# A graph layer's edge sums: both tiles of a pair in windows of 14 nodes, in two halves of a bank

## The chip, the cores and the metric

One core of a Trainium2 chip runs the kernel. The metric is the device time of one launch in microseconds (us); less is better. Three runs of the kernel before gave 643.05 (median), from 641.34 to 643.47.

## The reference

A layer of a graph network with typed edges and typed nodes: 3125 nodes of 128 features, 50000 edges sorted by the node they point to (`dst`), 16 edge types, 8 node types.

```python
h = jnp.maximum(_layernorm(x, axis=-1), 0.0)
hW = jnp.einsum('nd,tdf->tnf', h, W_edge) + b_edge[:, None, :]
msg = hW[etypes, src]
seg = dst * T + etypes
counts = segment_sum(ones, seg, num_segments=N * T)
msg = msg / counts[seg][:, None]
agg = segment_sum(msg, dst, num_segments=N)
hN = jnp.einsum('nd,tdf->tnf', h, W_node) + b_node[:, None, :]
out = hN[ntypes, jnp.arange(N)] + agg
return x + relu(out)
```

So for each node and edge type the mean of `h[src]` over the node's edges of that type is needed, and then one 128x128 matrix for each type.

## The kernel before

The edges are cut into 391 tiles of 128, two tiles make a pair, eight pairs make a group (`PPB`); in step with a group goes one block of 128 nodes (25 blocks). Three pairs (`LATE`) come first, then six rounds of 32 pairs (`BODY`), then a last pair of one tile. Each engine has its own program, and within an engine the order is the order of the code, with semaphores between engines.

POOL builds one gather a tile (L494: `indirect_dma_start` of 128 rows of `h`, as two fp16 parts, from a table in HBM into `G`). It may be twelve pairs ahead (`SLOTS`) and waits for the count `pair_mm` of pairs that PE has summed. The second tile of every eighth pair is not gathered: PE picks it with one-hots (L294, "fetch") that DVE compares (L285), and ACT copies it into `G` (L301).

DVE writes one-hots for a pair (`onehot`, L1068): row e of a tile's one-hot has a 1 in the column (edge type, node minus the first node of the pair). Sorted edges keep these nodes close together: 16 types x 24 nodes (`W`) = 384 columns for the second tile, 16 x 14 (`W0`) = 224 for the first, whose nodes begin where the pair's do. One-hots are written three pairs ahead of their use. PE multiplies `G` by them (`sums`, L776 to L796): per pair two matmuls of 384 columns and two of 224, one for each fp16 part, all four summed in one window of a PSUM bank. Four banks (`acc`) go round between pairs and quarters (`bank_of`), and `wait_bank` makes PE wait until DVE has taken out what the bank held four users before.

DVE adds the window of a pair to `S` (`add`, L1079), a ring of 4 x 128 nodes by 16 types, at a register offset, the pair's first node modulo 512. The offsets come from `windows` (L470): one load on DVE's queue takes up to four values from the row `ring_i`, once for four pairs. At the end of a round, `wrap` (L1120) adds what lies behind the ring's end to its start, and a memset (L1156) clears it.

In steps 0 to 3 of a group, the block of the group before is divided by its counts, a quarter (four types) at a time: PE spreads the inverse counts into a bank (L427), DVE multiplies `S` by it (`dve_quarter`, L453), PE multiplies the result by the edge matrices (L376); the node part (L347, L358, L360) and the finish (L461) follow. ACT clears the block of `S` again (L339). On DVE's program a step of a pair is: in steps 0 and 4 the load of offsets, in steps 0 to 3 a quarter, the one-hots of the pair three ahead, in steps 5 to 7 a fetch compare, and the add. On PE's a step is: in steps 0 to 3 the spread of a quarter, the sums, and then in steps 0 to 2 a part of the fetch, in step 3 the node part of the output, in steps 4 and 5 the edge matrices.

Between pairs 0 and 13 the edges are also counted (L772 on PE, L1039 and L1048 on DVE), and DVE inverts the counts (L1095 to L1114).

Before all this, PE broadcasts the row of the pairs' first nodes to all partitions; DVE subtracts it from `dst` and tests that every tile fits its window. The flag of this test chooses between this path and a general one (`Else`).

Of the kernel before, what the change touches and what calls it, by code (L numbers as in the profile page):

```python
# [25 lines left out]
def gnn_layer(nc, x, src, dst, etype, ntype, w_edge, b_edge, w_node, b_node, out):  # L26
# [4 lines left out]
    P = 128  # L31
# [9 lines left out]
    W = 24  # L41
    W0 = 14
# [5 lines left out]
    assert PAIRS - LATE - ITERS * BODY == 1 and NB == 4 * ITERS + 1 and R * W <= 512  # L48
# [9 lines left out]
    PER = BODY + 2  # L58
# [18 lines left out]
    with ctx:  # L77
# [42 lines left out]
        base_i = sb("base_i", [1, TC // 2], I32)  # L120
        ring_i = sb("ring_i", [1, TC // 2], I32)
# [614 lines left out]
        def _(pe):  # L736
# [8 lines left out]
            nc.tensor.matmul(acc[3][:, 0:TC // 2], ones[0:1, :], dst_t[0:1, 0:TC:2],  # L745
# [15 lines left out]
            with pe.If(bad < 1):  # L761
# [114 lines left out]
        def _(dve):  # L876
# [80 lines left out]
            for c in range(4):  # L957
# [4 lines left out]
            base_b = acc[3][:, 0:TC // 2]  # L962
            own(nc.vector.tensor_tensor(rel[:, :].rearrange("p (j a) -> p j a", a=2),
                                        dst_t[:, :].rearrange("p (j a) -> p j a", a=2),
                                        base_b[:, :].unsqueeze(2).to_broadcast([P, TC // 2, 2]), ALU.subtract))
# [285 lines left out]
```

## Time and profile before

| | before |
|---|---|
| median of three runs | 643.05 us |
| the profiled execution | 643.09 us, of which 641.2 are the span |
| mean granted clock of TensorE | 0.84 |
| PE busy | 485.8 us (76%), 3216 matmuls |
| DVE busy | 365.6 us (57%) |
| POOL busy | 377.1 us (59%) |
| ACT busy | 172.3 us (27%) |

The span is the time between the first and last instruction that the profiler saw. A busy share is a mean over stages: preparation until some 65 us, counting until 97, the inverse counts until 118, then the groups of pairs until the gathers end at about 603, and the rest without gathers. "PEclk" is the clock that TensorE was granted, 1.00 being 2.4 GHz and 0.50 being 1.2 GHz. "remote" and "issue" as what ended a wait mean that the profile shows no event of this core that ended it.

### The profile page before, as it was taken

How to read it: one execution, taken by the hardware profiler on the slowest of the kernel's cores; microseconds unless marked ns; L12 is line 12 of the kernel's file. 1: busy time of each engine (PE TensorE's matmuls, PEld its weight loads, DVE VectorE, ACT ScalarE, POOL GpSimd, SP SyncE). 2: the span in 40 equal slices, each digit the busy share in tenths (PEclk: the TensorE clock that was granted, in tenths of full speed). 3: DMA queues.
4: the chain of work that ended last, by engine and by line, in shares of the span. 5: the costliest groups of instructions: out<-in, count | busy, mean ns of one | idle time of the engine just before them, and what ended most of it. 6: DMA issues, size and time to landing. Idle time of an engine off the chain costs nothing.

```text
span 641.2 us, 9954 instructions
## 1 busy us (share of the span) xinstructions
PE 485.8 (76%) x3216; PEld 358.8 (56%) x3216; DVE 365.6 (57%) x986; ACT 172.3 (27%) x401; POOL 377.1 (59%) x385
## 2 busy tenths in 40 slices
PE   0241995789787978798978878888779788779797
PEld 0130782556655756565756656566457656647575
DVE  6931659666446555664745655565457446547553
ACT  2900227133123222312313231232223123123220
POOL 8176335666666667666666756666666666566300
PEclk9755556889789889878977987989898797889899
DMA  5531012222122112121211211211221111112100
GB/s 145 170 90 49 26 27 51 68 56 54 47 52 52 46 52 58 45 53 46 55 51 50 52 45 50 55 52 47 55 54 50 51 51 50 47 48 52 31 6 13
DMA packets 29088, 34.49 MB, mean 54 GB/s; under 512 B 7039, under 2 KB 22587, under 8 KB 28990
## 3 DMA queue, kind: packets, MB, share of 16 engines
q0 software_dynamic: 11776, 24.14, 14.8%
q1 hardware_dynamic: 15962, 8.96, 5.3%
q10 hardware_dynamic: 1296, 0.71, 0.4%
q8 instruction: 29, 0.48, 0.3%
q14 instruction: 25, 0.20, 0.1%
HBM read 30.03 MB, written 3.75 MB: 53 GB/s over the span
## 4 chain that ended last, share of the span: by engine, by line
PE 59%; issue 15%; DVE 13%; another core or an unknown queue 7%; DVEq 2%; DMA 2%; ACT 1%; SPq 1%; ACTq 0%
PE acc L789 17%; PE out_ps L376 15%; PE out_ps L358 8%; PE misc L294 5%; DVE S L1079 5%; PE acc L427 3%; DVE oh L1068 3%; PE node_ps L772 2%; PE node_ps L347 2%; PE misc L772 2%; PE out_ps L360 2%; DVEq L470 2%; DMA xs<-in_x_dram 1%; DVE union_c L285 1%
## 5 line engine op out<-in xcount | busy, mean ns | idle before, releaser
L494 POOL DMA_INDIRECT G<-h_table,src_t x368 | 363.5, 988 | 225.4 <-issue 96.9
L789 PE MATMUL acc<-oh,G 128*128 128x224 f16 (+1 forms) x782 | 153.0, 324 | 25.3 <-DVE S L1079 16.7
L1079 DVE TENSOR_TENSOR S<-S,acc 128x384 f32 x196 | 107.4, 548 | 104.2 <-remote 51.6
L376 PE MATMUL out_ps<-w_all,union_a 128*128 128x128 f32 (+1 forms) x768 | 119.9, 311 | 23.7 <-issue 23.4
L453 DVE TENSOR_TENSOR union_a<-S,acc 128x512 f32<-128x512 f32 (+1 forms) x100 | 67.0, 675 | 114.9 <-remote 88.2
L376 PEld LDWEIGHTS out_ps<-w_all,union_a 128*128 128x128 f32 (+1 forms) x768 | 110.9, 222 | 29.5 <-issue 28.9
L789 PEld LDWEIGHTS acc<-oh,G 128*128 128x128 f16 x782 | 72.5, 105 | 97.3 <-issue 67.8
L1068 DVE TENSOR_SCALAR oh<-iota,seg 128x384 f16<-128x384 f16 (+1 forms) x395 | 102.7, 317 | 4.0 <-issue 3.7
L294 PE MATMUL misc<-hh,union_c 128*128 128x256 f16 x575 | 81.5, 289 | 0.6 <-issue 0.4
L358 PE MATMUL out_ps<-w_all,hN 128*128 128x128 f32 (+1 forms) x384 | 59.0, 303 | 12.6 <-issue 12.0
L294 PEld LDWEIGHTS misc<-hh,union_c 128*128 128x128 f16 x575 | 59.4, 104 | 9.5 <-issue 1.3
L358 PEld LDWEIGHTS out_ps<-w_all,hN 128*128 128x128 f32 (+1 forms) x384 | 53.5, 213 | 14.8 <-issue 14.3
L322 ACT ACTIVATE dg<-id,wmask 128x128 f16<-128x128 f16 x200 | 60.8, 388 | 0.0
L301 ACT ACTIVATE G<-misc 128x256 f16<-128x256 f32 x23 | 8.8, 383 | 188.3 <-remote 175.4
L427 PE MATMUL acc<-union_b,ones_b 3*128 3x512 bf16 x100 | 38.9, 395 | 26.2 <-DVE union_a L453 13.8
L339 ACT ACTIVATE S<-zcol 128x2048 f32<-128x2048 f32 x23 | 43.9, 1909 | 31.1 <-DVE union_a L453 21.6
L329 ACT ACTIVATE bs<-bsel 40x128 f32<-40x128 f32 x25 | 7.7, 309 | 163.0 <-PE node_ps L347 96.5
L285 DVE TENSOR_TENSOR union_c<-src_r,union_d 128x1024 f16<-128x1024 f16 (+1 forms) x69 | 48.7, 706 | 2.4
L427 PEld LDWEIGHTS acc<-union_b,ones_b 3*128 3x128 bf16 x100 | 9.0, 91 | 48.5 <-issue 44.0
L347 PE MATMUL node_ps<-dg,hh 128*128 128x512 f16 x100 | 27.4, 398 | 7.0 <-ACT dg L322 7.0
L330 ACT ACTIVATE hN<-node_ps 128x1024 f32<-128x1024 f32 x25 | 25.0, 1000 | 0.0
L772 PE MATMUL misc<-union_c 128*16 128x44 f16 x140 | 13.1, 255 | 12.6 <-DVE union_c L1039 6.8
(112 smaller groups left out, 237.5 us busy)
## 6 DMA issues: line engine op xcount, KB each, us to landing
G<-h_table,src_t POOLq DMA_INDIRECT x368
h_table<-hh SPq DMA_DIRECT2D x5, 320.0 KB, 2.6
out_dram<-os SPq DMA_DIRECT2D x24, 64.0 KB
src_row<-in_src_dram SPq DMA_DIRECT2D x23, 64.0 KB
xs<-in_x_dram SPq DMA_DIRECT2D x4, 320.0 KB, 5.4
w_all<-in_L_gnn_W_node_dram SPq DMA_DIRECT2D x1, 512.0 KB
piece_table<-rc_p SPq DMA_DIRECT2D x1, 300.0 KB
union_b<-piece_table SPq DMA_DIRECT2D x12, 24.0 KB
```

The source lines that it names most:

```text
L285: nc.vector.tensor_tensor(fetch[:, first:end, :], src_r16[:, p:p + 1, :].to_broadcast([P, end - first, P]), node_of[:, first:end, :], ALU. ...
L294: last = nc.tensor.matmul(misc[:, 0:2 * D], fetch[:, k, :], hh[:, k, :], start=(k == 0), stop=(k == NB - 1))
L322: last = nc.scalar.activation(dg[:, p, k, :], id16[:, :], ACT.Copy, scale=wmask[:, bass.ds(b, 1), k])
L339: nc.scalar.activation(S[:, :, r * P:(r + 1) * P], zeros3, ACT.Copy).then_inc(zeroed, 1)
L358: nc.tensor.matmul(into[0:rows, 0:D], hN[:, p, k, 0:rows], w_all[:, R + k, :], start=(k == 0), stop=False)
L376: last = nc.tensor.matmul(into[0:rows, 0:D], Sn[:, p, t, 0:rows], w_all[:, t, :], start=False, stop=(t == R - 1))
L427: nc.tensor.matmul(bank_of(user)[:, 0:QT * P], ones_b[0:PIECES, :], pieces[:, m % 2, c0:c0 + QT * P], start=True, stop=True).then_inc(spre ...
L453: nc.vector.tensor_tensor(Sn[:, b % 2, types, 0:rows], S[:, types, r * P:r * P + rows], bank_of(user)[:, :].rearrange("p (t n) -> p t n", ...
L494: nc.gpsimd.indirect_dma_start(out=G[:, slot, :], out_offset=None, in_=h_table[:, :], in_offset=bass.IndirectOffsetOnAxis(ap=index, axis=0 ...
L789: last = nc.tensor.matmul(window[:, :, 0:w], G[:, 2 * g_slot + a, part * D:(part + 1) * D], oh[:, o, a, 0:R * w].rearrange("p (t n) -> p t ...
L1068: last = nc.vector.tensor_scalar(oh[:, o, a, 0:width], iota_w[:, 0:width], cols[:, a:a + 1], None, ALU.is_equal)
L1079: nc.vector.tensor_tensor(span, span, window[:, :, 0:w], ALU.add).then_inc(s_add, 1)
```

## The change

Both tiles of a pair now have windows of 14 nodes, and each tile's window begins at its own first edge. A pair has four matmuls of 224 columns: the first tile's two sum into the first half of the pair's bank (columns 0 to 223), the second's into the second half (224 to 447). DVE adds the halves one behind the other, each at its own offset in `S`, with the second tile's one-hot between the two adds; the second add waits until the first has been counted in `s_add`. The row of first edges has an entry for every tile, not every pair, so `windows` loads eight offsets for four pairs, as two loads. On PE the waits for one-hot and bank come ahead, and each tile's gather is waited for just ahead of its matmuls. The wrap and the memset are 14 nodes wide. The broadcast row, the subtraction and the tests in the preparation are twice as wide, and `seg` is written by one instruction in place of two.

```diff
-    W = 24
-    W0 = 14
+    W = 14
...
-    PER = BODY + 2
+    PER = 2 * BODY + 2
...
         def added_upto(pair):
 
             if pair < LATE:
-                return pair + 1
+                return 2 * (pair + 1)
             i, u = (pair - LATE) // BODY, (pair - LATE) % BODY
-            return LATE + i * PER + u + 1 - (1 if pair == PAIRS - 1 else 0)
+            return 2 * LATE + i * PER + 2 * (u + 1) - (2 if pair == PAIRS - 1 else 0)
+
+        def tile_window(pair, a):
+
+            half = bank_of(("pair", pair))[:, a * R * W:(a + 1) * R * W]
+            return half.rearrange("p (t n) -> p t n", n=W)
...
-            nc.tensor.matmul(acc[3][:, 0:TC // 2], ones[0:1, :], dst_t[0:1, 0:TC:2],
+            nc.tensor.matmul(acc[3][:, 0:TC], ones[0:1, :], dst_t[0:1, :],
...
                 def sums(pair, o):
 
+                    pe.wait_ge(oh_ready, pair + 1)
+                    wait_bank(pe, ("pair", pair))
                     for a in tiles_of(pair):
                         if not is_fetched(pair, a):
                             wait_landed(pe, gathers_upto(pair, a))
-                    pe.wait_ge(oh_ready, pair + 1)
-                    wait_bank(pe, ("pair", pair))
-                    window = bank_of(("pair", pair))[:, 0:R * W].rearrange("p (t n) -> p t n", n=W)
-                    g_slot = slot_of(pair)
-                    wide = len(tiles_of(pair)) - 1
-                    for a, w in ((1, W), (0, W0))[1 - wide:]:
                         for part in range(2):
-                            last = nc.tensor.matmul(window[:, :, 0:w],
-                                                    G[:, 2 * g_slot + a, part * D:(part + 1) * D],
-                                                    oh[:, o, a, 0:R * w].rearrange("p (t n) -> p t n", n=w),
-                                                    start=(a == wide and part == 0), stop=(a == 0 and part == 1))
+                            last = nc.tensor.matmul(tile_window(pair, a),
+                                                    G[:, 2 * slot_of(pair) + a, part * D:(part + 1) * D],
+                                                    oh[:, o, a, :].rearrange("p (t n) -> p t n", n=W),
+                                                    start=(part == 0), stop=(part == 1))
                     last.then_inc(pair_mm, 1)
...
-                def onehot(o, cols, tiles=2):
-
-                    for a, width in ((0, R * W0), (1, R * W))[0:tiles]:
-                        last = nc.vector.tensor_scalar(oh[:, o, a, 0:width], iota_w[:, 0:width], cols[:, a:a + 1],
-                                                       None, ALU.is_equal)
-                    last.then_inc(oh_ready, 1)
-
-                def add(pair, at, adds):
-
-                    dve.wait_ge(pair_mm, BODY + pair + 1)
+                def onehot(o, cols, a, tiles=2):
+                    if a < tiles:
+                        last = nc.vector.tensor_scalar(oh[:, o, a, :], iota_w, cols[:, a:a + 1], None, ALU.is_equal)
+                        if a == tiles - 1:
+                            last.then_inc(oh_ready, 1)
+
+                def add(pair, a, at, adds):
+
+                    if a == 0:
+                        dve.wait_ge(pair_mm, BODY + pair + 1)
                     dve.wait_ge(s_add, adds)
-                    w = W if len(tiles_of(pair)) == 2 else W0
-                    span = S[:, :, bass.ds(at, w)]
-                    window = bank_of(("pair", pair))[:, 0:R * W].rearrange("p (t n) -> p t n", n=W)
-                    nc.vector.tensor_tensor(span, span, window[:, :, 0:w], ALU.add).then_inc(s_add, 1)
+                    span = S[:, :, bass.ds(at, W)]
+                    nc.vector.tensor_tensor(span, span, tile_window(pair, a), ALU.add).then_inc(s_add, 1)
                 dve.wait_ge(seg_ready, 1)
-                onehot(1, seg[:, 0:2])
-                onehot(2, seg[:, 2:4])
-                onehot(3, seg[:, 4:6])
-                at = windows(ring_i, 0, LATE, DVE)
+                for a in range(2):
+                    onehot(1, seg[:, 0:2], a)
+                    onehot(2, seg[:, 2:4], a)
+                    onehot(3, seg[:, 4:6], a)
+                at = windows(ring_i, 0, 2 * LATE, DVE)
...
-                    onehot(j, seg[:, 2 * ahead:2 * ahead + 2])
-                    add(j, at[j], j)
+                    for a in range(2):
+                        onehot(j, seg[:, 2 * ahead:2 * ahead + 2], a)
+                        add(j, a, at[2 * j + a], 2 * j + a)
...
-                            at = windows(ring_i, LATE + i * BODY + u, 4, DVE)
+                            at = windows(ring_i, 2 * pair, 8, DVE)
...
-                        onehot((u + 3) % 4, seg[:, 2 * ahead:2 * ahead + 2], len(tiles_of(ahead)) if ahead < PAIRS else 2)
+                        ahead_tiles = len(tiles_of(ahead)) if ahead < PAIRS else 2
+                        onehot((u + 3) % 4, seg[:, 2 * ahead:2 * ahead + 2], 0, ahead_tiles)
                         if v in (5, 6, 7) and b < NB - 2:
                             if v == 5 and b == 0:
                                 dve.wait_ge(count_set, 2)
                             dve_fetch(dve, b, b % 2, b // 2, v - 5)
-                        add(pair, at[u % 4], n0 + done)
-                        done += 1
+                        add(pair, 0, at[2 * (u % 4)], n0 + done)
+                        onehot((u + 3) % 4, seg[:, 2 * ahead:2 * ahead + 2], 1, ahead_tiles)
+                        add(pair, 1, at[2 * (u % 4) + 1], n0 + done + 1)
+                        done += 2
```

Below is DVE's program at the end of a round, before: the last pair's add, the wrap and the memset (in other groups these two are absent), the finish of a block, then the next group's load of offsets, first quarter, one-hots and add.

```order
L1079 ISA [waits s_add,pair_mm]
L1079 TENSOR_TENSOR S<-S,acc 128x16x24
L1120 TENSOR_TENSOR S<-S 128x16x24 [waits s_add,zeroed]
L1156 MEMSET S 128x16x24 [waits s_add]
L461 SCALAR_TENSOR_TENSOR os<-out_ps,xs 128x128 [waits os_free,out_mm]
L470 TENSOR_LOAD ring_i
L453 TENSOR_TENSOR union_a<-S,acc 128x512 [waits spread,s_add,zeroed,out_mm]
L1068 TENSOR_SCALAR oh<-iota,seg 128x224
L1068 TENSOR_SCALAR oh<-iota,seg 128x384
L1079 ISA [waits s_add,pair_mm]
L1079 TENSOR_TENSOR S<-S,acc 128x16x24
```

The same place of the changed kernel, from the last pair's first add on (L1063 are the one-hots, L1073 the adds, L474 the loads, L457 the quarter).

```order
L1073 TENSOR_TENSOR S<-S,acc 128x16x14
L1063 TENSOR_SCALAR oh<-iota,seg 128x224
L1073 ISA [waits s_add]
L1073 TENSOR_TENSOR S<-S,acc 128x16x14
L1116 TENSOR_TENSOR S<-S 128x16x14 [waits s_add,zeroed]
L1155 MEMSET S 128x16x14 [waits s_add]
L465 SCALAR_TENSOR_TENSOR os<-out_ps,xs 128x128 [waits os_free,out_mm]
L474 TENSOR_LOAD ring_i x2
L457 TENSOR_TENSOR union_a<-S,acc 128x512 [waits spread,s_add,zeroed,out_mm]
L1063 TENSOR_SCALAR oh<-iota,seg 128x224
L1073 ISA [waits s_add,pair_mm]
L1073 TENSOR_TENSOR S<-S,acc 128x16x14
```

A second one-hot and a second add with a wait of its own stand behind the first add, and two loads stand ahead of the quarter where one stood. One-hots are now on both sides of the first add, in place of both ahead of it.

PE's program in steps 1 and 2 of the second group, before: the sums of step 1, a part of the fetch (L294), the spread for step 2 (L427), the sums of step 2.

```order
L789 MATMUL acc<-oh,G 128x384 [waits oh_ready,s_add,landed1,landed0]
L789 MATMUL acc<-oh,G 128x384
L789 MATMUL acc<-oh,G 128x16x14 x2
L294 MATMUL misc<-hh,union_c 128x256 [waits fetch_oh]
L294 MATMUL misc<-hh,union_c 128x256 x7
L427 MATMUL acc<-union_b,ones_b 128x512 [waits s_add,piece_in0]
L789 MATMUL acc<-oh,G 128x384 [waits oh_ready,s_add,landed3,landed2]
```

The same place of the changed kernel (L431 is the spread, L293 the fetch).

```order
L789 MATMUL acc<-oh,G 128x224 [waits landed0,s_add,oh_ready]
L789 MATMUL acc<-oh,G 128x224
L789 MATMUL acc<-oh,G 128x224 [waits landed1]
L789 MATMUL acc<-oh,G 128x224
L293 MATMUL misc<-hh,union_c 128x256 [waits fetch_oh]
L293 MATMUL misc<-hh,union_c 128x256 x7
L431 MATMUL acc<-union_b,ones_b 128x512 [waits s_add,piece_in0]
L789 MATMUL acc<-oh,G 128x224 [waits landed2,s_add,oh_ready]
```

PE's instructions keep their number and order; the second tile's gather is waited for two matmuls later, and the wait for `s_add` counts two adds a pair.

## Rows read from the trace of the kernel before

**Rows 1.** The page: busy time of each engine, and the chain by engine.

```profile
PE 485.8 (76%) x3216; PEld 358.8 (56%) x3216; DVE 365.6 (57%) x986; ACT 172.3 (27%) x401; POOL 377.1 (59%) x385
...
PE 59%; issue 15%; DVE 13%; another core or an unknown queue 7%; DVEq 2%; DMA 2%; ACT 1%; SPq 1%; ACTq 0%
```

**Rows 2.** Busy time by stage: length, busy us, granted clock, DMA share, GB/s.

```profile
65.00:97.00 32.00, 31.54 (x330) 26.43 (x329) 19.32 (x63) 7.78 (x63) 11.53 (x12) 0.50 0.10 26
97.00:118.00 21.00, 10.73 (x49) 5.84 (x49) 18.23 (x31) 11.46 (x27) 13.38 (x12) 0.72 0.30 71
118.00:603.00 485.00, 395.18 (x2477) 289.37 (x2478) 274.71 (x718) 125.02 (x254) 313.19 (x321) 0.88 0.20 50
603.00:641.00 38.00, 34.11 (x255) 26.66 (x253) 20.13 (x53) 7.06 (x14) 0.40 (x1) 0.99 0.04 11
```

**Rows 3.** Lines by form: busy us, mean ns of one, idle before, its releasers.

```profile
L789 PE MATMUL acc<-oh,G 128*128 128x384 f16 x390 | 109.0, 365 | 24.2 <-DVE S L1079 16.7 <-issue 7.3
L1079 DVE TENSOR_TENSOR S<-S,acc 128x384 f32 x195 | 107.0, 549 | 104.0 <-remote 51.6 <-PE acc L789 47.9 <-issue 4.4
L789 PE MATMUL acc<-oh,G 128*128 128x224 f16 x392 | 78.1, 283 | 1.1 <-issue 0.9
L453 DVE TENSOR_TENSOR union_a<-S,acc 128x512 f32<-128x512 f32 x96 | 65.7, 687 | 114.7 <-remote 88.2 <-issue 12.3 <-PE acc L427 9.9
L1068 DVE TENSOR_SCALAR oh<-iota,seg 128x384 f16<-128x384 f16 x197 | 65.4, 332 | 0.1
L1068 DVE TENSOR_SCALAR oh<-iota,seg 128x224 f16<-128x224 f16 x198 | 59.7, 302 | 3.9 <-issue 3.7
L1079 DVE TENSOR_TENSOR S<-S,acc 128x224 f32 x1 | 0.4, 390 | 0.2 <-DVE S L1120 0.2
```

**Rows 4.** Waits: engine, what waits, for whom; us in all, times, longest us.

```profile
POOL G L494 <- issue: 96.9, 303, 1.7
DVE union_a L453 <- remote: 88.2, 22, 6.0
...
PE acc L789 <- DVE S L1079: 16.7, 16, 2.4
...
PE acc L427 <- DVE union_a L453: 13.8, 8, 2.3
...
PE acc L427 <- DVE S L1079: 6.9, 6, 2.6
```

**Rows 5.** Timeline of PE and DVE at one boundary of groups: start, us, instruction.

```profile
314.78 0.55 DVE L1079 TENSOR_TENSOR S<-S,acc 128x384 f32 x1
...
315.48 0.68 PE L789 MATMUL acc<-oh,G 128*128 128x384 f16 x4 [1.11 <-DVE S L1079]
...
315.70 0.69 DVE L453 TENSOR_TENSOR union_a<-S,acc 128x512 f32<-128x512 f32 x1 [0.17 <-issue]
...
316.73 0.55 DVE L1079 TENSOR_TENSOR S<-S,acc 128x384 f32 x1
...
317.38 0.69 DVE L453 TENSOR_TENSOR union_a<-S,acc 128x512 f32<-128x512 f32 x1
```

**Rows 6.** The loads of offsets on DVE's queue: ns, least/median/most.

```profile
L470 DVEq TENSOR_LOAD <-ring_i x50: 311/964/998, 35.9 to 625.3; - x50
```

**Rows 7.** Timeline of PE, POOL and DVE at the first pair.

```profile
41.15 1.20 PE L789 MATMUL acc<-oh,G 128*128 128x384 f16 x4
...
60.89 0.94 POOL L494 DMA_INDIRECT G<-h_table,src_t  x1 [0.30 <-issue]
...
65.27 0.56 DVE L1079 TENSOR_TENSOR S<-S,acc 128x384 f32 x1 [5.34 <-remote]
```

**Rows 8.** The chain that ended last, from 65 to 118 us: start, us.

```profile
67.36 1.13 PE acc L789 x4
...
97.38 0.43 DVEq L470
```

More of the change, by code:

```diff
@@ L47, in gnn_layer @@
     ITERS = (PAIRS - LATE) // BODY
-    assert PAIRS - LATE - ITERS * BODY == 1 and NB == 4 * ITERS + 1 and R * W <= 512
+    assert PAIRS - LATE - ITERS * BODY == 1 and NB == 4 * ITERS + 1 and 2 * R * W <= 512
     AHEAD = 128
@@ L119, in gnn_layer @@
         nviol = sb("nviol", [P, 2], F32)
-        base_i = sb("base_i", [1, TC // 2], I32)
-        ring_i = sb("ring_i", [1, TC // 2], I32)
+        base_i = sb("base_i", [1, TC], I32)
+        ring_i = sb("ring_i", [1, TC], I32)
         quad_i = sb("quad_i", [1, QUADS], I32)
@@ L961, in _ @@
             dve.wait_ge(base_bc, 1)
[L962 to L965, printed above, removed]
+            base_b = acc[3][:, 0:TC]
+            own(nc.vector.tensor_tensor(rel[:, :], dst_t[:, :], base_b, ALU.subtract))
             own(nc.vector.tensor_tensor(relq[:, :].rearrange("p (j a) -> p j a", a=4),
                                         dst_t[:, 0:4 * QUADS].rearrange("p (j a) -> p j a", a=4),
-                                        base_b[:, 0:2 * QUADS:2].unsqueeze(2).to_broadcast([P, QUADS, 4]),
+                                        base_b[:, 0:4 * QUADS:4].unsqueeze(2).to_broadcast([P, QUADS, 4]),
                                         ALU.subtract))
@@ L974, in _ @@
             V2 = V1 + 4 * QUADS
-            V3 = V2 + PAIRS
+            V3 = V2 + 2 * PAIRS
             V4 = V3 + QUADS - 2
             dve.wait_ge(consts, 6)
-            own(nc.vector.tensor_tensor(viol[:, V2:V3], base_b[:, 0:PAIRS], pair16[:, :], ALU.subtract))
-            own(nc.vector.tensor_copy(quad_f[:, :], base_b[:, 0:2 * QUADS:2]))
+            own(nc.vector.tensor_tensor(viol[:, V2:V3].rearrange("p (j a) -> p j a", a=2),
+                                        base_b[:, 0:2 * PAIRS].rearrange("p (j a) -> p j a", a=2),
+                                        pair16[:, :].unsqueeze(2).to_broadcast([P, PAIRS, 2]), ALU.subtract))
+            own(nc.vector.tensor_copy(quad_f[:, :], base_b[:, 0:4 * QUADS:4]))
             settle()
@@ L999, in _ @@
             nc.vector.tensor_copy(flag[:, :], misc[0:1, 256:257]).then_inc(flag_ready, 1)
-            own(nc.vector.tensor_copy(base_i[:, :], dst_t[0:1, 0:TC:2]))
+            own(nc.vector.tensor_copy(base_i[:, :], dst_t[0:1, :]))
             own(nc.vector.tensor_copy(quad_i[:, :], dst_t[0:1, 0:4 * QUADS:4]))
@@ L1004, in _ @@
             dve.wait_ge(et_out, 3)
-            own(nc.vector.scalar_tensor_tensor(seg[:, 0:TC:2], et_t[:, 0:TC:2], float(W0), rel[:, 0:TC:2],
-                                               ALU.mult, ALU.add))
-            settle()
-            nc.vector.scalar_tensor_tensor(seg[:, 1:TC:2], et_t[:, 1:TC:2], float(W), rel[:, 1:TC:2],
+            nc.vector.scalar_tensor_tensor(seg[:, :], et_t[:, :], float(W), rel[:, :],
                                            ALU.mult, ALU.add).then_inc(seg_ready, 1)
@@ L1123, in body @@
                 def body(i, first):
-                    n0 = LATE + i * PER
+                    n0 = 2 * LATE + i * PER
                     done = 0
@@ L1161, in body @@
                             dve_finish(dve, 0, 0)
-                    assert done == (PER if i < ITERS - 1 else BODY)
+                    assert done == (PER if i < ITERS - 1 else 2 * BODY)
                 body(0, True)
@@ L1165, in _ @@
                     body(i, False)
-                adds = LATE + (ITERS - 1) * PER + BODY
-                at = windows(ring_i, PAIRS - 1, 1, DVE)
+                adds = 2 * LATE + (ITERS - 1) * PER + 2 * BODY
+                at = windows(ring_i, 2 * PAIRS - 2, 1, DVE)
                 for q in range(4):
@@ L1170, in _ @@
                 wrap(NB - 2, adds)
-                add(PAIRS - 1, at[0], adds + 1)
+                add(PAIRS - 1, 0, at[0], adds + 1)
                 for q in range(4):
```

3 lines of the change are left out of this document (1 added, 2 removed).

## The prediction

> **What bounds the kernel now.** I read the page's busy line and chain first. PE is busy 76% of the span, POOL 59%, DVE 57%, and the chain that ended last is PE for 59%, "issue" 15%, DVE 13% [rows 1]. No engine is full, so I read busy time by stage [rows 2]. From 65 to 97 us PE is busy 31.54 of 32.00 at a granted clock of 0.50 (1.2 GHz): PE alone sets this stage. From 97 to 118 DVE is busy 18.23 of 21.00. From 118 to 603, where the groups of eight pairs run (22 of them, 22.0 us each), PE has 395.18 of 485.00, DVE 274.71, POOL 313.19. After 603 no gathers are left and PE has 34.11 of 38.00.
>
> What ends PE's waits in the long stage decides this case, so the table of waits comes next [rows 4]. `acc L789` waits for DVE's add 16 times, 16.7 us in all; the spread of a quarter waits for DVE 8 times with 13.8. The timeline at a boundary of groups shows such a place [rows 5]: the sums at 315.48 start when the add of 314.78 has ended. So PE, the busiest engine, is held back by DVE in about 16 of 22 groups, at the boundary.
>
> One thing the views do not explain. The first pair's matmuls run at 41.15, yet DVE's add of them starts at 65.27, "remote", after the gather of 60.89, the last before POOL stood [rows 7]. The same word ends 51.6 us of DVE's waits before adds and 88.2 before quarters [rows 3, 4]. While POOL builds gathers in a row, PE's work seems to be signalled late, whatever its size. I have no cause; I only keep it as stretches in which shorter matmuls give nothing: 51.6 + 88.2 = 139.8 us, 29% of 485, about two pairs of eight.
>
> **What the change does, part by part.** *PE.* Two matmuls of a pair go from 384 to 224 columns: 365 - 283 = 82 ns each [rows 3], 390 of them, 32.0 us if every one counts, 0 if PE waits anyway. In a group 16 x 0.082 = 1.31; with six pairs of eight counting, -0.98.
>
> *DVE's adds.* One add of 549 ns becomes two of 390 (the one add of 224 columns in the trace) [rows 3]: 195 x (780 - 549) = +45.0 us. The second waits for the first's signal; add to quarter takes 317.38 - 316.73 = 0.65, of which 0.55 is the add, so 0.10 for a signal [rows 5]. Between the two stands a one-hot, which covers it.
>
> *DVE's one-hots.* 197 x (332 - 302) = -5.9 us [rows 3]. The second tile's stands behind the first add now, still three pairs ahead of the sums that read it: no wait from that. In the three steps with a fetch, DVE's fetch compare stands ahead of the first add as before.
>
> *DVE's window loads.* A load of four ring offsets takes 964 ns on DVE's queue [rows 6]; eight offsets are two loads: 49 x 0.964 = +47.2 us. Today the sequencer can run a load while the data path works through an add and a finish: at 315.70 the quarter had stood only 0.17 behind them [rows 5]. The second add's wait takes that lead away, since the sequencer stands at it until shortly before the add. Behind the loads on DVE stand the quarter, a one-hot and the next add; PE's spreads and sums wait for those two, and POOL for the sums.
>
> All of DVE's part is +86.3 us, 3.9 a group, against 218.7 us that DVE stands before adds and quarters [rows 3]. Hidden whole it costs 0, exposed whole 3.9 a group. I take it from the boundary [rows 5]. Before: add at 314.78, quarter at 315.70, 0.92 apart. After: first add 0.39, one-hot 0.30, then the loads 2 x 0.96 can start, 2.6 in all, plus 0.1 of issue, less the 0.25 by which the first add starts earlier with one one-hot fewer ahead of it: 2.5, so +1.6. It counts where PE waits for DVE at that place, 16 of 22 groups: +1.16 a group on average. The other pair of loads, before the fifth pair of a group, has PE's edge and node matmuls beside it and costs nothing; if that cover is gone, the same 1.6 again, 35 us in all, which is the top end.
>
> *Setup.* The row of first edges and its tests are twice as wide: five instructions of DVE over some 200 to 400 columns more, at 0.33 for 384 columns [rows 3] below 1.7 us. They lie behind POOL's first gathers until 60.89 and the stand until 65.27 [rows 7]: 0.
>
> *By stage.* 65 to 97: six times 1.13 for a pair's sums on the chain at half clock, from 67.36 to 95.56 [rows 8]; 160 of 608 columns go: 6 x 1.13 x 160/608 = -1.8. From 97 to 118, DVE on the path: two more adds' worth (2 x 0.23) and two loads, 0.43 on the chain at 97.38 and 0.96 later: +0.5 + 1.4 = +1.9 [rows 3, 6, 8]. 118 to 603: 22 x (1.16 - 0.98) = +4.0. After 603: twelve pairs are left at most, -12 x 0.164 x 6/8 = -1.5, and one boundary at +1.2: -0.3.
>
> Sum: 643.09 - 1.8 + 1.9 + 4.0 - 0.3 = 646.9. The profiled execution (643.09, span 641.2) lies 0.04 above the median of 643.05, so the sum needs no correction.
>
> **Weighed against the Trainium skill.** The rows show PE standing with "issue" and DVE with "remote" for 139.8 us while POOL builds [rows 3, 4]. The Trainium skill, "SBUF — State Buffer", section "Who interferes with whom", says that PE and ACT never wait on anyone for SBUF's ports. By that rule PE's late signals would be PE's own time, which fewer columns shorten; that is rival B. The trace speaks against it only by the coincidence in time [rows 7].
>
> The granted clock is 0.88 from 118 to 603 and 0.50 from 65 to 97 [rows 2]. The Trainium skill, "TensorE: Matmul & The Clock Gate", section "HAM oscillation — how this bites in real kernels", has PE fall to half clock where waits come between short bursts of matmuls. More waits for DVE at the boundaries would by that rule take clock as well; that is rival D. The row of 65 to 97 shows half clock with PE busy throughout, which the waits alone do not explain.
>
> **The rivals.** *A* is the sum above: 647, own range 641 to 656 (DVE's cost 0.9 to 1.6 a group).
>
> *B: DVE's additions are hidden and PE's saving counts.* For it: DVE stands 218.7 us, more than twice what is added; the waits of PE for DVE are only 16.7 + 13.8 + 6.9 = 37.4 us in all [rows 4]. Against: these waits lie exactly where the loads go. It decides where DVE reaches the boundary over 1.6 us ahead of PE. Whole saving: 643 - 32 + 2 = 613; half of it, since the late signals stay: about 629. Faster.
>
> *C: nothing counts.* If POOL's credit of twelve pairs sets the pace, PE and DVE only exchange waits: 643. Against it: POOL's gathers are busy for 313.19 of the 485 us, and 96.9 at most lie between one and the next; that is 410, so POOL has 75 us to spare [rows 2, 4].
>
> *D: the clock falls, or both loads of a group are exposed.* The price of the clock: 0.84, the mean of the whole run, in place of 0.88 [rows 2] on PE's 395.18 us is 395.18 x (0.88/0.84 - 1) = +18.8; of the second load, up to +35. About 665. It decides when PE waits for DVE twice a group in place of once.
>
> That the 14 columns do not hold a tile is out: 14 columns held every first tile of a pair already, the 392 matmuls of 224 columns [rows 3].
>
> **How the numbers follow.** A 0.45, B 0.34, C 0.08, D 0.13. About 0.3%, 1.9 us, is what a measurement of this kernel can tell from no change. Of A some 0.08 lies within it; of B 0.02: faster 0.32, same 0.18, slower 0.50. The time is A's, 646.9. The range leaves out the lower third of B and the upper half of D: 624 to 662.
>
> **What would show it.** A: the table of waits has PE waiting for DVE's add or quarter longer at the boundary, with 2.5 us from the first add of a group's last pair to the next quarter; two loads of about 0.96 in a row on DVE's queue there; a pair's sums at about 0.68 x 448/608 = 0.50 us where they took 0.68 [rows 5]. B: those waits no longer than 37.4 us, PE's busy time down by about 30 and the span with it. C: PE's and DVE's idle time grow by what they saved. D: a granted clock below 0.86 from 118 to 603. The sum is wrong in its first term if the 224-column matmuls of the second tile take over 283 ns, in its second if an add of 224 columns does not take 390 (one row is thin ground), and altogether if the late signals move with the length of the matmuls.

## The result and the profile after

The changed kernel takes 651.6 us (median of 10 runs, 648.33 to 654.52) against 643.44 for the kernel before beside it: a ratio of 1.0116, 95% interval 1.0087 to 1.0144. It is slower, as forecast, by 8.2 us where 3.8 were forecast. A second comparison on another chip gave 1.0151 (1.0117 to 1.0186). The runs come from four chips, on which the kernel before took 643.4 (this comparison), 651.6 (e1 to e4), 648.4 (e5 to e8) and 642.8 us (e9 to e12); so only ratios to it are compared between chips. The profiled execution of the changed kernel took 654.78, 3.2 above its median and above all ten of the runs behind that median.

The page and the busy time by stage of the changed kernel answer to [rows 1, 2]; the first line is the busy time of each engine, the second the chain by engine, the rest are stages (length, busy us, granted clock, DMA share, GB/s).

```profile
PE 477.2 (73%) x3216; PEld 361.3 (55%) x3216; DVE 384.9 (59%) x1179; ACT 172.4 (26%) x401; POOL 378.6 (58%) x385
...
PE 26%; DVE 24%; issue 16%; another core or an unknown queue 10%; DVEq 8%; DMA 0%; ACT 0%; SPq 0%
...
65.00:97.00 32.00, 29.93 (x330) 26.41 (x329) 20.57 (x71) 8.14 (x65) 11.82 (x13) 0.50 0.10 26
97.00:118.00 21.00, 9.46 (x49) 5.84 (x49) 17.09 (x32) 11.11 (x26) 13.22 (x12) 0.72 0.30 69
118.00:603.00 485.00, 382.40 (x2458) 286.08 (x2459) 289.40 (x884) 122.83 (x252) 312.57 (x319) 0.83 0.20 50
```

PE's share of the chain went from 59% to 26%, and DVE with its queue from 15% to 32%. That reads like a kernel that DVE has slowed everywhere. The events at the ends of the stages do not bear that out. These are, of the kernel before and then of the changed one, the first and the twenty-first finish of a block in the long stage, and the last gather.

```profile
139.78 0.28 DVE L461 SCALAR_TENSOR_TENSOR os<-out_ps,xs 128x128 f32<-128x128 f32 x1
...
587.56 0.28 DVE L461 SCALAR_TENSOR_TENSOR os<-out_ps,xs 128x128 f32<-128x128 f32 x1
...
602.46 0.94 POOL L494 DMA_INDIRECT G<-h_table,src_t  x1 [0.30 <-issue]
```

```profile
141.00 0.28 DVE L465 SCALAR_TENSOR_TENSOR os<-out_ps,xs 128x128 f32<-128x128 f32 x1
...
589.93 0.28 DVE L465 SCALAR_TENSOR_TENSOR os<-out_ps,xs 128x128 f32<-128x128 f32 x1
...
605.29 0.95 POOL L498 DMA_INDIRECT G<-h_table,src_t  x1 [0.30 <-issue]
```

Twenty groups of the long stage took 587.56 - 139.78 = 447.78 us before and 589.93 - 141.00 = 448.93 after: 22.39 and 22.45 each. What lies before them cost 1.2. From the last gather to the end of the span it was 641.2 - 602.5 = 38.7, and is 652.6 - 605.3 = 47.3. So of 11.4 us in the two profiled spans, 8.6 lie in the part without gathers.

That is one execution of each. The same twenty groups took 445.08 us in e11 and 450.66 in e12, two variants of the kernel before on one chip with equal spans of 639.9; so a difference of a few us in this stage cannot be read from two traces. What they do rule out is a long stage that is 20 us longer or shorter.

Two stretches of that part, DVE alone, show what is late there.

```profile
606.56 0.28 DVE L1063 TENSOR_SCALAR oh<-iota,seg 128x224 f16<-128x224 f16 x1 [1.64 <-issue]
...
612.10 0.38 DVE L1073 TENSOR_TENSOR S<-S,acc 128x224 f32 x1
...
612.92 0.28 DVE L465 SCALAR_TENSOR_TENSOR os<-out_ps,xs 128x128 f32<-128x128 f32 x1
614.94 0.69 DVE L457 TENSOR_TENSOR union_a<-S,acc 128x512 f32<-128x512 f32 x1 [1.73 <-issue]
```

DVE stands 1.64 us at the loads of step 4 and 1.73 at those of the boundary. In the kernel before, the boundary in the long stage [rows 5] had 0.17, and the one in this part, at 608.74, 0.45. From the last pair's first add to the quarter it is 614.94 - 612.10 = 2.84 us.

The waits (engine, what waits, for whom; us, times, longest) answer to [rows 4].

```profile
POOL G L498 <- issue: 96.9, 309, 1.0
...
DVE union_a L457 <- remote: 63.9, 18, 5.2
...
DVE oh L1063 <- issue: 38.1, 23, 1.9
...
DVE union_a L457 <- issue: 35.3, 21, 1.9
PE acc L789 <- DVE S L1073: 25.7, 28, 3.2
...
PE acc L789 <- DVE oh L1063: 14.8, 16, 2.1
...
PE acc L431 <- DVE union_a L457: 12.0, 8, 2.2
```

The two rows of DVE with "issue" are the loads: 38.1 + 35.3 = 73.4 us of DVE standing, as 44 stands of some 1.67, where the kernel before has 12.3 + 3.7 [rows 3]. "remote" before quarters fell from 88.2 to 63.9. So part of DVE's new work took the place of time in which it stood anyway.

Two lines by form answer to [rows 3]: the sums and the adds, all of 224 columns now.

```profile
L789 PE MATMUL acc<-oh,G 128*128 128x224 f16 x782 | 128.6, 297 | 53.2 <-DVE S L1073 25.7 <-DVE oh L1063 14.8 <-issue 12.7
L1073 DVE TENSOR_TENSOR S<-S,acc 128x224 f32 x391 | 150.8, 386 | 61.7 <-remote 45.4 <-PE acc L789 14.0 <-issue 2.0
```

### The profile page after: what moved, and what is told of

Its sections match the earlier page's. It is cut to its first block, busy times and chain, and to the rows that moved or that the text cites. A ratio compares the mean times of both kernels' runs of the same rounds, so it can differ in the third digit from the quotient of the medians.

```text
span 652.6 us, 10223 instructions
## 1 busy us (share of the span) xinstructions
PE 477.2 (73%) x3216; PEld 361.3 (55%) x3216; DVE 384.9 (59%) x1179; ACT 172.4 (26%) x401; POOL 378.6 (58%) x385
## 4 chain that ended last, share of the span: by engine, by line
PE 26%; DVE 24%; issue 16%; another core or an unknown queue 10%; DVEq 8%; DMA 0%; ACT 0%; SPq 0%
DVE S L1073 14%; DVEq L474 7%; PE acc L789 7%; DVE oh L1063 5%; PE out_ps L375 5%; PE out_ps L357 5%; PE misc L293 4%; PE acc L431 2%; PE node_ps L346 1%; DVE union_c L284 1%; DVE union_a L457 1%; PE misc L375 1%; PE out_ps L359 1%; DVEq L1073 1%
## 5 line engine op out<-in xcount | busy, mean ns | idle before, releaser
L1073 DVE TENSOR_TENSOR S<-S,acc 128x224 f32 x391 | 150.8, 386 | 61.7 <-remote 45.4
L789 PE MATMUL acc<-oh,G 128*128 128x224 f16 x782 | 128.6, 297 | 53.2 <-DVE S L1073 25.7
L1063 DVE TENSOR_SCALAR oh<-iota,seg 128x224 f16<-128x224 f16 x395 | 113.8, 289 | 38.1 <-issue 38.1
L457 DVE TENSOR_TENSOR union_a<-S,acc 128x512 f32<-128x512 f32 (+1 forms) x100 | 67.2, 675 | 113.0 <-remote 63.9
L375 PE MATMUL out_ps<-w_all,union_a 128*128 128x128 f32 (+1 forms) x768 | 98.7, 279 | 9.9 <-issue 9.7
L293 PE MATMUL misc<-hh,union_c 128*128 128x256 f16 x575 | 100.7, 330 | 4.0 <-issue 3.9
L375 PEld LDWEIGHTS out_ps<-w_all,union_a 128*128 128x128 f32 (+1 forms) x768 | 91.8, 191 | 13.3 <-issue 13.0
L293 PEld LDWEIGHTS misc<-hh,union_c 128*128 128x128 f16 x575 | 67.2, 117 | 21.8 <-issue 6.0
L431 PE MATMUL acc<-union_b,ones_b 3*128 3x512 bf16 x100 | 46.4, 472 | 41.7 <-issue 13.8
L357 PE MATMUL out_ps<-w_all,hN 128*128 128x128 f32 (+1 forms) x384 | 65.4, 339 | 2.7 <-issue 2.7
L357 PEld LDWEIGHTS out_ps<-w_all,hN 128*128 128x128 f32 (+1 forms) x384 | 64.0, 255 | 4.3 <-issue 3.5
L338 ACT ACTIVATE S<-zcol 128x2048 f32<-128x2048 f32 x23 | 44.0, 1912 | 37.3 <-DVE union_a L457 35.3
L431 PEld LDWEIGHTS acc<-union_b,ones_b 3*128 3x128 bf16 x100 | 9.3, 95 | 70.1 <-issue 64.6
```

The source lines that it names most:

```text
L293: last = nc.tensor.matmul(misc[:, 0:2 * D], fetch[:, k, :], hh[:, k, :], start=(k == 0), stop=(k == NB - 1))
L357: nc.tensor.matmul(into[0:rows, 0:D], hN[:, p, k, 0:rows], w_all[:, R + k, :], start=(k == 0), stop=False)
L375: last = nc.tensor.matmul(into[0:rows, 0:D], Sn[:, p, t, 0:rows], w_all[:, t, :], start=False, stop=(t == R - 1))
L431: nc.tensor.matmul(bank_of(user)[:, 0:QT * P], ones_b[0:PIECES, :], pieces[:, m % 2, c0:c0 + QT * P], start=True, stop=True).then_inc(spre ...
L457: nc.vector.tensor_tensor(Sn[:, b % 2, types, 0:rows], S[:, types, r * P:r * P + rows], bank_of(user)[:, :].rearrange("p (t n) -> p t n", ...
L789: last = nc.tensor.matmul(tile_window(pair, a), G[:, 2 * slot_of(pair) + a, part * D:(part + 1) * D], oh[:, o, a, :].rearrange("p (t n) -> ...
```

## The experiments

The theories are those of the prediction and two that the trace after suggested. **A**: PE's saving counts in six of eight pairs, DVE's loads cost 1.16 us a group on average, and the sum is a small loss. **H**: in the long stage something that goes with POOL's gathers holds the work, so neither the saving nor the cost counts there. **O**: the second tile's one-hot, now behind the first add, is what PE waits for.

**PE's part alone.**

```diff
-                    for a, w in ((1, W), (0, W0))[1 - wide:]:
+                    for a, w in ((1, W if pair < LATE + PPB else W0), (0, W0))[1 - wide:]:
```

> The kernel before, but from the third group on the second tile's two matmuls have 224 columns in place of 384; DVE still adds 24 nodes, so the sums are not the reference's. It is PE's part of the change alone. By the sum (A), six pairs of eight count: -0.98 us a group in 20 groups and -1.5 after the gathers: about 643.4 - 21 = 622. The rival H, that in the long stage the work is held by something else while POOL builds gathers, so that neither PE's saving nor DVE's additions count there: only the end without gathers gains, 640 to 643.

(By the edit the narrow matmuls begin with pair 11, in the second group.) Measured: 650.5 against 651.56, ratio 0.9977 (0.9962 to 0.9993). By the ratio PE's saving alone is worth 1.5 us (0.4 to 2.4), not 21. That term of A falls; H's range holds the ratio, though its "640 to 643" was written for the first chip.

**One load in place of two.**

```diff
-                            at = windows(ring_i, 2 * pair, 8, DVE)
+                            at = windows(ring_i, 2 * pair, 4, DVE)
...
-                        add(pair, 0, at[2 * (u % 4)], n0 + done)
+                        add(pair, 0, at[u % 4], n0 + done)
...
-                        add(pair, 1, at[2 * (u % 4) + 1], n0 + done + 1)
+                        add(pair, 1, at[u % 4], n0 + done + 1)
```

> The changed kernel with one load of four offsets for four pairs, as before the change, in place of two; both halves are added at the same offset, so the sums are not the reference's. By the sum (A) the second load costs 0.96 us where PE waits for DVE at a boundary, 16 of 22 groups, and about 1 us each between 97 and 118 and after the gathers: 651.6 - 17 = 634. By rival H it counts only outside the long stage: 651.6 - 1 - 2 = 648 to 650.

Measured: ratio 1.0040 (1.0018 to 1.0062), against 1.0116 and 1.0151 of the unaltered change. The second loads cost 0.8 to 1.1%, 5 to 7 us (with the intervals 3 to 10), a third of A's 17 and more than H's 1.6 to 3.6. Where they cost it is told after the fourth run.

**One-hots ahead of the add.**

```diff
-                        onehot((u + 3) % 4, seg[:, 2 * ahead:2 * ahead + 2], 0, ahead_tiles)
+                        for a in range(2):
+                            onehot((u + 3) % 4, seg[:, 2 * ahead:2 * ahead + 2], a, ahead_tiles)
...
-                        onehot((u + 3) % 4, seg[:, 2 * ahead:2 * ahead + 2], 1, ahead_tiles)
```

> The changed kernel with both one-hots ahead of the first add, as before the change. By the sum (A) the one-hot's place costs nothing: 651.6, or up to 2 more, as the first add starts 0.25 us later. The rival O says that the second tile's one-hot, which now waits behind the first add and so behind PE's signal for a pair, lets PE run one pair less ahead: the 14.8 us that PE now waits for one-hots in the trace of the changed kernel go at least in half, 637 to 645.

Measured: ratio 1.0165 (1.0142 to 1.0187): not faster than the change as it is. O falls. The trace of this run has no wait of PE's matmuls for one-hots among its longer ones, and this row in its place, where the change had 25.7 us in 28 waits:

```profile
PE acc L789 <- DVE S L1073: 43.3, 38, 3.6
```

25.7 + 14.8 = 40.5 had become 43.3: the wait changed its name.

**Aligned loads.**

```diff
-        ring_i = sb("ring_i", [1, TC], I32)
+        ring_i = sb("ring_i", [1, TC + 4], I32)
...
-            own(nc.vector.tensor_scalar(ring_i[:, :], base_i[:, :], RING - 1, None, ALU.bitwise_and))
+            own(nc.vector.tensor_scalar(ring_i[:, 2:TC + 2], base_i[:, :], RING - 1, None, ALU.bitwise_and))
...
-                            at = windows(ring_i, 2 * pair, 8, DVE)
+                            at = windows(ring_i, 2 * pair + 2, 8, DVE)
```

> The changed kernel with the row of offsets moved by two entries, so that each load of four offsets starts at a multiple of four entries. One such load stands in the trace of the changed kernel at 36.8 us and took 364 ns, the others (which start two entries off) 960. If the place in the row decides, each load goes from 0.96 to 0.36. By the sum (A) 1.2 us at each boundary where PE waits, 16 of 22, and 1.2 each at two places of the rest: 651.6 - 21 = 630. By rival H only 651.6 - 1.2 - 2.4 = 648. If the place doesn't decide, loads stay at 960 and the time at 651.6.

Measured: ratio 1.0085 (1.0064 to 1.0106). The loads did what was expected (ns, least/median/most), the first row of the changed kernel and the second of this run:

```profile
L474 DVEq TENSOR_LOAD <-ring_i x99: 364/964/1255, 36.8 to 632.6; - x99
```

```profile
L474 DVEq TENSOR_LOAD <-ring_i x99: 337/342/993, 36.9 to 638.3; - x99
```

99 loads at 0.62 us less are 61 us of DVE, and the ratio moved by 0.3 to 0.7%. The waits show where the gain went. In this run DVE's stands at the loads are 19.8 us in place of 73.4, and "remote" before quarters is 86.0 in place of 63.9:

```profile
DVE union_a L457 <- remote: 86.0, 21, 6.4
...
DVE union_a L457 <- issue: 10.3, 21, 0.6
...
DVE oh L1063 <- issue: 9.5, 23, 0.7
```

The part after the last gather shows where even these 0.3 to 0.7% came from. The rows are that part of the changed kernel, of its second profile (e5), of the one-load run (e2) and of this run.

```profile
605.30:652.60 47.30, 38.85 (x254) 30.47 (x253) 22.89 (x69) 7.62 (x15) 0.93 (x1) 0.84 0.03 9
```

```profile
611.40:656.30 44.90, 35.35 (x251) 27.71 (x249) 22.64 (x69) 7.06 (x14) 0.91 (x1) 0.92 0.04 10
```

```profile
613.00:652.80 39.80, 33.23 (x246) 26.22 (x244) 20.98 (x65) 7.09 (x14) 0.92 (x1) 0.96 0.04 10
```

```profile
614.40:653.70 39.30, 34.60 (x260) 28.05 (x259) 22.71 (x69) 7.65 (x15) 0.92 (x1) 0.96 0.04 11
```

44.9 and 47.3 us with two slow loads, 39.8 with one, 39.3 with two quick ones, 38.7 before the change. So 5 to 8 us go with the loads here, as much as the median of e2 gained; part of it comes by the clock, 0.84 and 0.92 with two slow loads and 0.96 in the other two. The median of e4 gained only 2 to 4, though its end is as short and its two quick loads together (0.68 us) take less than e2's one. On this chip its twenty groups took 459.47 us and those of e2 456.72; that is within what such traces differ by, so why e4 is 0.45% slower than e2 stays open. Neither run leaves room in the long stage for the 25.5 us that A had there for the loads.

**The change again.** No edit.

> The changed kernel, unaltered, beside the others on the same chip: the first comparison gave 1.0116 times the kernel before. Theory A and rival H both expect that ratio again, about 1.009 to 1.014; if this chip gives another one, the ratios of the experiments are to be read against it.

Measured: 658.47 against 648.37, ratio 1.0151 (1.0117 to 1.0186). The loss stands; its size is between 0.9 and 1.9% over the two intervals.

**Without gathers, before and after.**

```diff
-                for pair in range(LATE, PAIRS):
+                for pair in range(LATE, SLOTS):
...
-                        if not is_fetched(pair, a):
+                        if not is_fetched(pair, a) and pair < SLOTS:
```

> The kernel before with gathers for the first twelve pairs only; later sums read rows that stand there, without a wait, so the output is not the reference's. It shows what PE and DVE need by themselves. By rival H (the long stage is held while POOL builds) the hold-ups go: the long stage has 395 us of PE work at a granted clock of 0.88, so a group takes 17 to 18.5 us in place of 22.0, and the whole 80 to 110 us less than the kernel before. If the hold-ups are not POOL's, under 30 less.

> The changed kernel in the same form, gathers for the first twelve pairs only. By theory A the change is worth +0.2 us a group here too: 4 to 8 us above the kernel before without gathers. By rival H the hold-ups have so far covered both sides of the change, and what the end without gathers showed comes out everywhere: two places of loads a group at +1.5 each against PE's -1.3: 20 to 45 us above.

Measured: 492.45 (0.7591, 0.7564 to 0.7617) and 543.25 (0.8376, 0.8347 to 0.8406). Without gathers the change costs 51 us, 10%, five to six times what it costs with them. That is above even H's 20 to 45. The stretch from 118 to 450, before and after:

```profile
118.00:450.00 332.00, 329.73 (x2467) 249.69 (x2468) 269.98 (x718) 125.02 (x254) 0.00 (x0) 1.00 0.04 10
```

```profile
118.00:450.00 332.00, 292.73 (x2165) 231.05 (x2166) 252.00 (x779) 108.47 (x220) 0.00 (x0) 0.93 0.04 9
```

Before, PE is busy 329.73 of 332.00: a group takes 15.4 us at PE's pace. After, PE has 292.73 and DVE 252.00, and neither looks full; but loads are not counted as busy. By an estimate, four loads of 0.964 in each group of 17.4 us are 332 / 17.4 x 4 x 0.964 = 74 us, which makes DVE 326 of 332. So the bound seems to have gone from PE to DVE; e9 tests this. A boundary of this run (PE and DVE) shows the wait that the prediction spoke of, and the clock that goes with it: the granted clock is 1.00 (2.4 GHz) from 309 to 311 us and, after PE's stand of 2.15, 0.50 (1.2 GHz) from 313.8 to 315.8. The spread takes 0.58 there where it took 0.38 at 309.32, and a pair's sums 0.90 where they took 0.54 at 310.30.

```profile
309.32 0.38 PE L431 MATMUL acc<-union_b,ones_b 3*128 3x512 bf16 x1
...
310.30 0.54 PE L789 MATMUL acc<-oh,G 128*128 128x224 f16 x4 [0.59 <-DVE S L1073]
...
313.03 0.69 DVE L457 TENSOR_TENSOR union_a<-S,acc 128x512 f32<-128x512 f32 x1 [1.88 <-issue]
...
313.87 0.58 PE L431 MATMUL acc<-union_b,ones_b 3*128 3x512 bf16 x1 [2.15 <-DVE union_a L457]
...
314.87 0.90 PE L789 MATMUL acc<-oh,G 128*128 128x224 f16 x4 [0.42 <-DVE S L1073]
```

**A credit of six pairs.**

```diff
-    SLOTS = 12
+    SLOTS = 6
```

> The kernel before with POOL allowed six pairs ahead in place of twelve; nothing else. By rival H a hold-up lasts until POOL has used its credit and stands, so with half the credit hold-ups are shorter: 20 to 50 us less. If POOL's credit only covers the landing of gathers (theory A), nothing, or some us more where PE waits for a landing.

Measured: 640.07 against 648.37, ratio 0.9877 (0.9846 to 0.9908). It beats the kernel before and the changed one, by less than H's 20 to 50. The first finish of a block came at 122.38, 17 us ahead of the first trace of the kernel before, but the last gather at 610.4, hardly before the 611.4 of e5 on the same chip. What can be seen is the end: after the last gather only six pairs are left, 637.7 - 610.4 = 27.3 us of work in place of 38.7.

```profile
610.40:637.70 27.30, 23.15 (x179) 18.91 (x177) 10.40 (x28) 3.51 (x4) 0.93 (x1) 0.98 0.05 13
```

**Aligned loads without gathers.** The edits of e4 and of e7 together.

> The changed kernel without gathers after the first twelve pairs, as in e7, and with the aligned loads of e4 (342 ns in place of 964); the output is not the reference's. In e7 DVE's 252.0 us of work from 118 to 450 and some 73 us of loads fill 325 of 332 us. Theory L: the loads make DVE the bound there. Four loads a group at 0.62 less are 2.5 us of 17.4, so a group takes 14.9 us, now at PE's pace (15.46 before, less up to 1.1): 480 to 492 us, at or under the kernel before without gathers (0.759 of the kernel before). Rival: the second adds and their waits are the bound, and the loads lie beside them: over 525.

Measured: 478.66, ratio 0.7451 (0.7426 to 0.7475), against 0.8376 in e7 and 0.7591 in e6. Theory L holds: 9% of what the kernel before takes goes, without gathers, with nothing but the loads' place in the row, and the change is then 1.8% better than the kernel before in the same form. A group takes (429.47 - 146.88) / 19 = 14.87 us by its finishes, 14.9 forecast. PE is busy 322.27 of 332.00 again and heads the chain, but DVE is as full: 297.93 and, by the same estimate, some 30 of loads (332 / 14.87 x 4 x 0.342). So the two now share the bound:

```profile
118.00:450.00 332.00, 322.27 (x2561) 259.54 (x2561) 297.93 (x919) 129.08 (x265) 0.00 (x0) 0.99 0.04 11
```

**POOL's start, after and before.** The first with the edits of e4, the second on the kernel before:

```diff
-                    if pair >= SLOTS:
+                    credit = 4 if pair < 18 else SLOTS
+                    if pair >= credit:
...
-                        pool.wait_ge(pair_mm, BODY + pair - SLOTS + 1)
+                        pool.wait_ge(pair_mm, BODY + pair - credit + 1)
```

> The changed kernel with aligned loads, and with POOL only four pairs ahead until pair 18, twelve from there on. In e8 the counting began at 51.8 in place of 67.3, as POOL stood after twelve gathers and not after 24. By rival H the start gives 18 to 25 us here and the long stage stays as it was: 0.970 to 0.985 of the kernel before. If the gain of e8 was not the start's, 1.008 as e4.

> The kernel before with the same rule for POOL's start, nothing else. By rival H 18 to 25 us less, 0.962 to 0.973 of the kernel before; the difference to e10 is then what the change with aligned loads is worth. By theory A the start is worth nothing: 1.00.

Measured: 1.0055 (1.0030 to 1.0080) and 1.0015 (0.9994 to 1.0035). H's expectation for both fell: the start came 20 us earlier and the end did not. The trace of the second shows the gain given back. POOL, allowed twelve pairs, builds from 101.43 without a stand. From 118 us on PE's matmuls of a fetch, which wait for nothing that the profile shows, go out one by one, up to 2.8 us apart, and DVE waits:

```profile
101.43 0.94 POOL L494 DMA_INDIRECT G<-h_table,src_t  x1 [2.12 <-PE acc L790]
...
117.75 0.94 POOL L494 DMA_INDIRECT G<-h_table,src_t  x1 [0.30 <-issue]
...
126.15 0.37 PE L294 MATMUL misc<-hh,union_c 128*128 128x256 f16 x1 [1.70 <-issue]
...
128.25 0.37 PE L294 MATMUL misc<-hh,union_c 128*128 128x256 f16 x1 [1.73 <-issue]
...
130.24 0.94 POOL L494 DMA_INDIRECT G<-h_table,src_t  x1 [0.30 <-issue]
133.96 0.55 DVE L1080 TENSOR_TENSOR S<-S,acc 128x384 f32 x1 [23.63 <-remote]
134.61 0.94 POOL L494 DMA_INDIRECT G<-h_table,src_t  x1 [3.43 <-remote]
```

A "remote" of 23.63 us, as long as the first pair's add came behind its sums [rows 7] (65.27 - 41.15 = 24.1), stands now beside the 24 gathers that build up the lead of twelve pairs. Eight such matmuls take 1.04 us together in the kernel before at 317.94, while POOL builds as well, so it is not every gather that does it. The forty-eighth gather starts at 117.75 here and at 117.47 in the kernel before. The two runs also price the change with aligned loads: 1.0055 against 1.0015, still some 0.4% slower, with intervals that just meet. Where that lies was not separated; the preparation's 1.0 us is part of it.

**Half rows.**

```diff
-                out=G[:, slot, :], out_offset=None, in_=h_table[:, :],
+                out=G[:, slot, 0:cols], out_offset=None, in_=h_table.rearrange("n (a d) -> (n a) d", d=cols),
...
-        def gather(pool, slot, index, done):
+        def gather(pool, slot, index, done, cols=2 * D):
```

with `cols` half as large from pair 12 on.

> The kernel before, but from the thirteenth pair on each gather fetches only half of a row (256 bytes in place of 512), as many gathers and rows as before; the output is not the reference's. If the bytes of the gathers hold the long stage, it goes halfway to the kernel without gathers: some 70 us less. If building and landing so many rows holds it, whatever their size, under 10 us less.

Measured: ratio 0.9996 (0.9978 to 1.0014). The bytes of the gathers do not hold the long stage; rows and gathers were as many as before.

**What stays open** is why PE stands while POOL builds. The runs show that it goes with the gathers (e6) and not with their bytes (e12), and that neither fewer columns on PE nor quicker loads on DVE move the kernel by more than some tenths of a per cent (e1, e4). One trace (e11) shows it beside the building of a lead of twelve pairs, with PE's instructions going out singly. A cost per PE instruction would fit e1, in which the columns shrink and the instructions stay as many; that is not shown. Whether building the rows or landing them does it was not tried, nor fewer PE instructions.

## Why the prediction was right or wrong

The sign, the time (646.9 forecast with 624 to 662; 651.6 measured) and A's own range of 641 to 656 came out, in good part by luck: the two large terms of the long stage, neither of which was there in its size, cancelled, and the part after the gathers, which had a small gain, holds the larger part of the loss in both profiles of the change.

*Preparation, 0.* It cost 1.0 us: the second pair's sums, the first ones after POOL's stand, are at 68.28 where they were at 67.29. The cover by POOL's gathers was no cover, as the gathers moved with it: the gather of 60.89 [rows 7] came at 61.89.

*Counting, -1.8.* The sums of pairs 1 and 6 are 95.49 - 67.29 = 28.20 us apart before and 95.14 - 68.28 = 26.86 after: 1.34 in five steps, 1.6 in six. Right, a little over.

*97 to 118, +1.9.* From the sixth pair's sums to the last step of the inverse counts 112.26 - 95.49 = 16.77 before, 113.25 - 95.14 = 18.11 after: +1.3. Right in sign and place.

*Long stage, +4.0.* It measured +1.15 over twenty groups in one pair of traces, which cannot be told from +4.0 or from 0. The step that failed is not the difference; both of its halves were wrong. The saving of PE, 22 x 0.98 = 21.6 us, is worth 1.5 in the whole kernel (e1), and the loads, 22 x 1.16 = 25.5, are worth 5 to 7 in the whole kernel (e2), most of it after the gathers. The prediction saw the 139.8 us that the views did not explain, and took them as a fixed 29% of each group off PE's saving; they gave way: "remote" before quarters shrank by 24.3 us as DVE's loads grew, and by e4 it came back when the loads were quick. (These 139.8 us are DVE's stands alone; where the prediction speaks of PE's "issue" beside them, that is another time.) A reading failed as well. The prediction placed all 16 waits of PE's sums for DVE at the boundary, from one of them [rows 5]. By the blocks' finishes only eight stand within 0.3 us behind one, as at 315.48; the others stand 1 to 10 us off, the longest among them:

```profile
481.60 1.17 PE L789 MATMUL acc<-oh,G 128*128 128x384 f16 x4 [2.44 <-DVE S L1079]
```

The block before it finished at 472.00. So the trace of the kernel before gave eight of 22 groups, not 16.

*The size at a boundary, 2.5 us from first add to quarter.* It is 2.84 where it can be seen (612.10 to 614.94). The mechanism was right and decides the kernel once gathers are gone (e7, e9). Step 4 was given PE's edge and node matmuls as cover; in the part without gathers the cover failed: the chain of the changed kernel runs through both of its loads.

```profile
604.92 0.60 DVEq L474
605.55 0.96 DVEq L474
```

*After the gathers, -0.3.* It was +8.6 in the profiled execution. In the second profile, on another chip, it was +6.2 (44.9 against 38.7); how much the long stage lost there stays open, as the kernel before has no trace on that chip. It was priced with one boundary at 1.2, an average over the long stage, where a stage without gathers should have had both places of loads at their full 1.6. In the profiled execution the clock took about half: the 32 matmuls of one block's edges at the end, of the changed kernel and of the kernel before,

```profile
639.20 6.36 PE L375 MATMUL misc<-w_all,union_a 128*128 128x128 f32 x32
```

```profile
630.31 3.84 PE L376 MATMUL misc<-w_all,union_a 128*128 128x128 f32 x32
```

ran at a granted clock of 0.58 and of 1.00. They and the two groups of matmuls ahead of them (L357 at 633.46, L431 at 637.38) are 4.1 us longer than before. PE had stood 0.27 and 0.83 us for DVE's adds shortly before the clock fell, and 2.15 us in e7 before 313.87. The Trainium skill, "TensorE: Matmul & The Clock Gate", section "HAM oscillation — how this bites in real kernels", describes this: PE falls to half clock where waits come between short bursts of matmuls. Both places agree with it.

*The signs.* Those of A came in part: PE's waits for DVE's adds and quarters grew from 37.4 to 25.7 + 12.0 + 9.2 = 46.9 us, and two loads stand in a row at the boundary. An add took 386 ns, as said. A matmul of 224 columns took 297 on average where the sum had 283, by its own sign an error of the first term; the granted clock was lower too. PE's busy time fell by 8.6 us, not by B's 30.

*The rivals.* B fell with e1: PE's narrower matmuls alone give 0.2%. Behind B stood the rule of the Trainium skill, "SBUF — State Buffer", section "Who interferes with whom", that PE never waits on anyone for SBUF's ports. No run here shows at what PE stands, so none tells for or against that rule; the step from it to B, that PE's own time must shrink with its columns, is what e1 refutes. C, that nothing counts in the long stage, was given 0.08 and comes nearest to what the long stage did, though not for its reason: with half of POOL's credit the last gather came no later than e5's (e8). Its argument against itself, that POOL has 75 us to spare, was drawn from busy times and did not ask what else goes with a gather. D's sign came, a granted clock of 0.83 from 118 to 603 where it asked for under 0.86, but not its cost: e1, with nothing new on DVE, has 0.83 there too and is no slower. Its mechanism shows where gathers are absent, at the end and in e7.

## What to carry to other kernels

Before a saving on one engine is set against a cost on another, ask whether either counts: a run that makes one engine's part of the change alone (e1) and one without the transfers (e6, e7) told more here than the rows of waits. A stage in which a wait's end is not explained is a bound until shown otherwise, and the stretches where it is present and absent need prices of their own. Where register loads stand in front of work, look at where their row starts before counting them.

## What the runs showed of the hardware

- A load of four offsets on DVE's queue took 342 ns (median) where it started at a multiple of four entries (e4, e9), and 964 where it started two entries off (the changed kernel) or three (the kernel before).
- From 37 to 97 us the granted clock is listed as 0.50 in some executions (the kernel before, the changed one) and as 1.00 in others (e5, e12), while the matmuls take as long: in the counting stage a pair's sums take 0.93 us both in the changed kernel and in e5, 5.37 us from one pair to the next, and 0.54 at a listed 1.00 in e7. So the listing of that stretch does not tell the clock, and the lengths of the matmuls do.
- Eleven runs of the kernel before on one chip (the set of e5 to e8) had a mean granted clock of 0.83 to 0.84 in six and about 0.90 in five, with medians of 648.5 and 648.4 us. The two listings of that stretch alone make a difference of 0.50 x 60 / 641 = 0.05 in the mean, so the mean clock of a run of this kernel says nothing of its time.
- Gathers of 256 bytes a row and of 512 cost the kernel the same (e12: 0.9996).
